# A gated recurrence as a pipeline over groups, and a spread of linear attention on ScalarE

## The edit

Recurrence: the loop over passes of two groups becomes a list of 13 slots over single groups. In slot g, VectorE takes u of group g+1 out of PSUM, makes the moments of group g+4's input, the variances of group g-1's output, the taps of g+1 and the recurrence of g; the other engines are ordered to match. Buffers of most tiles go from two to one, those of the gate to three. The mean square comes from VectorE's moments, inverse roots from a power on GpSimd, which also scales the input; the fourth tap with its biases is made by ScalarE straight from PSUM; TensorE sums twice the input (a product with a doubled identity) and the bias (a product with one row of ones) into the bank of the output product; ScalarE applies the layer norm from there. The first load of X has a semaphore of its own. The loops are unrolled.

Linear attention: of the four spreads of a group the last is made by ScalarE, as eight copies of 128x128 with a scale; the bias sum of the group before, which frees the bank of the dense product, stands between VectorE's two pairs of spreads, and its variances follow in the same slot.

The diff without the lines of the recurrence that are taken out (they stand above) and without most declarations:

```diff
-        sp.dma_start(X[:, s, :], a["x"][s].rearrange("b t d -> t b d")).then_inc(loaded["x"], 16)
+        sp.dma_start(X[:, s, :], a["x"][s].rearrange("b t d -> t b d")).then_inc(loaded["x" if c else "x_first"], 16)
...
+        turn_bank, u_bank, gate_bank, abc_bank, out_bank = bank[0], bank[1], bank[2], bank[3:6], bank[6:8]
+        twice, half = m.sb("twice", [P, P]), m.sb("half", [P, GB])
+        one_row, bias_row = m.sb("one_row", [1, P]), m.sb("bias_row", [1, GB, D])
...
+        u, conv = m.sb("u", [P, GB, PAD + T]), m.sb("conv", [P, GB, T])
+        gate, us = [m.sb(f"gate{n}", [P, N]) for n in range(3)], m.sb2("us", [P, N])
+        a, b, c = m.sb("a", [P, N]), m.sb("b", [P, N]), m.sb("c", [P, N])
...
+        SLOTS = range(-4, GROUPS + 1)
+        CONSTS = 6
...
+            def roots(g):
+                pool.wait_ge(moments_ready, g + 1)
+                if g:
+                    pool.wait_ge(xn_ready, g)
+                steps.done(pool.tensor_tensor(mean_sq[:], xmv[:, :, 0], xmv[:, :, 0], ALU.mult))
+                steps.wait()
+                steps.done(pool.tensor_tensor(mean_sq[:], mean_sq[:], xmv[:, :, 1], ALU.add))
+                steps.wait()
+                steps.done(pool.tensor_scalar(mean_sq[:], mean_sq[:], 1e-6, None, ALU.add))
+                steps.wait()
+                pool.tensor_tensor(rrms[:], mean_sq[:], half[:], ALU.pow).then_inc(rrms_ready, 1)
+
+            def scaled(g):
+                pool.wait_ge(rrms_ready, g + 1)
+                if g >= 2:
+                    pool.wait_ge(turned, g - 1)
+                pool.tensor_tensor(xn[g % 2][:], inputs(g), over_last(rrms[:], D), ALU.mult).then_inc(xn_ready, 1)
+
+            def shifts(g):
+                p = g % 2
+                pool.wait_ge(var_ready, g + 1)
+                if g >= 2:
+                    pool.wait_ge(x_ready, g - 1)
+                steps.done(pool.tensor_scalar(neg_mean[:], mv[p][:, :, 0], -1.0, None, ALU.mult))
+                steps.done(pool.tensor_scalar(vare[:], mv[p][:, :, 1], LN_EPS, None, ALU.add))
+                steps.wait()
+                steps.done(pool.tensor_tensor(rstd[p][:], vare[:], half[:], ALU.pow))
+                steps.wait()
+                pool.tensor_tensor(shift[p][:], neg_mean[:], rstd[p][:], ALU.mult).then_inc(shift_ready, 1)
+                pool.wait_ge(shift_ready, g + 1)
+
...
+            pool.tensor_copy(bias_row[:], w["out_b"][0:1, :].unsqueeze(1).to_broadcast([1, GB, D])).then_inc(consts_ready, 1)
+            pool.wait_ge(consts_ready, CONSTS)
+            for g in SLOTS:
+                if live(g + 4):
+                    roots(g + 4)
+                if live(g - 1):
+                    shifts(g - 1)
+                if live(g + 4):
+                    scaled(g + 4)
...
+            def activated(g):
+                act.wait_ge(conv_ready, g + 1)
+                if g >= 2:
+                    act.wait_ge(y_ready, g - 1)
+                act.activation(by_seq(us[g % 2][:]), conv[:], ACT.Silu).then_inc(us_ready, 1)
+
+            def begin(g):
+                act.wait_ge(u_ready, g + 1)
+                if g:
+                    act.wait_ge(us_ready, g)
+                act.activation(conv[:], by_seq(u_bank[:]), ACT.Identity, bias=first_b[:], scale=w["conv_w"][:, PAD:PAD + 1]).then_inc(begun, 1)
+                if g >= 3:
+                    act.wait_ge(y_ready, g - 2)
+                act.activation(gate[g % 3][:], gate_bank[:], ACT.Silu, bias=w["in_b"][:, 1:2]).then_inc(gate_ready, 1)
+
+            def coefficients(g):
+                act.wait_ge(params_ready, g + 1)
+                if g:
+                    act.wait_ge(y_ready, g)
+                act.activation(a[:], abc_bank[0][:], ACT.Sigmoid, bias=w["param_b"][:, 0:1])
+                act.activation(b[:], abc_bank[1][:], ACT.Tanh, bias=w["param_b"][:, 1:2])
+                act.activation(c[:], abc_bank[2][:], ACT.Sigmoid, bias=w["param_b"][:, 2:3]).then_inc(abc_ready, 1)
+
+            def take_xn(g):
+                act.wait_ge(turned, g + 1)
+                if g >= 2:
+                    act.wait_ge(in_ready, g - 1)
+                act.activation(xnT[g % 2][:], turn_bank[:], ACT.Copy, scale=w["norm_w"][:]).then_inc(xnT_ready, 1)
+
+            def norm(g):
+                act.wait_ge(shift_ready, g + 1)
+                for s in range(GB):
+                    last = act.activation(X[:, g * GB + s, :], out_bank[g % 2][:, s * D:(s + 1) * D], ACT.Identity, bias=shift[g % 2][:, s:s + 1], scale=rstd[g % 2][:, s:s + 1])
+                last.then_inc(x_ready, 1)
+
...
+            for g in SLOTS:
+                if live(g):
+                    activated(g)
+                if live(g + 1):
+                    begin(g + 1)
+                if live(g):
+                    coefficients(g)
+                if live(g + 3):
+                    take_xn(g + 3)
+                if live(g - 1):
+                    norm(g - 1)
...
+            def out_product(g):
+                pe.wait_ge(y_ready, g + 1)
+                for s in range(GB):
+                    last = pe.matmul(out_bank[g % 2][:, s * D:(s + 1) * D], y[:, cols(s)], w["out_w"][:], start=False, stop=(s == GB - 1))
+                last.then_inc(out_ready, 1)
+
+            def parameters(g):
+                pe.wait_ge(us_ready, g + 1)
+                if g:
+                    pe.wait_ge(abc_ready, g)
+                for k in range(3):
+                    last = pe.matmul(abc_bank[k][:], w["param_w"][:, k * D:(k + 1) * D], us[g % 2][:], start=True, stop=True)
+                last.then_inc(params_ready, 1)
+
+            def turn(g):
+                pe.wait_ge(xn_ready, g + 1)
+                if g:
+                    pe.wait_ge(xnT_ready, g)
+                for s in range(GB):
+                    last = pe.transpose(turn_bank[:, cols(s)], xn[g % 2][:, s, :], ident[:])
+                last.then_inc(turned, 1)
+
+            def project(g):
+                pe.wait_ge(xnT_ready, g + 1)
+                if g:
+                    pe.wait_ge(u_ready, g)
+                    pe.wait_ge(gate_ready, g)
+                pe.matmul(u_bank[:], w["in_w"][:, 0:D], xnT[g % 2][:], start=True, stop=True)
+                pe.matmul(gate_bank[:], w["in_w"][:, D:2 * D], xnT[g % 2][:], start=True, stop=True).then_inc(in_ready, 1)
+
+            def residual(g):
+                if g >= 2:
+                    pe.wait_ge(x_ready, g - 1)
+                pe.matmul(out_bank[g % 2][:], twice[:], inputs(g), start=True, stop=False)
+                pe.matmul(out_bank[g % 2][:], one_row[:], bias_row[:], start=False, stop=False)
+
+            pe.wait_ge(consts_ready, CONSTS)
+            pe.wait_ge(loaded["x_first"], 16)
+            for g in SLOTS:
+                if g == -2:
+                    pe.wait_ge(loaded["x"], 16 * (GROUPS // 2 - 1))
+                if live(g - 1):
+                    out_product(g - 1)
+                if live(g):
+                    parameters(g)
+                if live(g + 3):
+                    turn(g + 3)
+                if live(g + 2):
+                    project(g + 2)
+                if live(g):
+                    residual(g)
...
+            def taken(g):
+                dve.wait_ge(in_ready, g + 1)
+                if g:
+                    dve.wait_ge(conv_ready, g)
+                dve.tensor_scalar(u[:, :, PAD:], by_seq(u_bank[:]), w["in_b"][:, 0:1], None, ALU.add).then_inc(u_ready, 1)
+
+            def moments(g):
+                if g:
+                    dve.wait_ge(moments_ready, g)
+                for s in range(GB):
+                    last = dve.bn_stats(xstats[:, s, :], X[:, g * GB + s, :])
+                seq.done(last)
+                seq.wait()
+                if g:
+                    dve.wait_ge(rrms_ready, g)
+                for s in range(GB):
+                    last = dve.bn_aggr(xmv[:, s, :], xstats[:, s, :])
+                last.then_inc(moments_ready, 1)
+
+            def variances(g):
+                dve.wait_ge(out_ready, g + 1)
+                if g:
+                    dve.wait_ge(var_ready, g)
+                for s in range(GB):
+                    last = dve.bn_stats(stats[:, s, :], out_bank[g % 2][:, s * D:(s + 1) * D])
+                seq.done(last)
+                seq.wait()
+                if g >= 2:
+                    dve.wait_ge(shift_ready, g - 1)
+                for s in range(GB):
+                    last = dve.bn_aggr(mv[g % 2][:, s, :], stats[:, s, :])
+                last.then_inc(var_ready, 1)
+
+            def convolve(g):
+                dve.wait_ge(u_ready, g + 1)
+                dve.wait_ge(begun, g + 1)
+                for k in range(PAD):
+                    if k:
+                        seq.wait()
+                    last = dve.scalar_tensor_tensor(conv[:], u[:, :, k:k + T], w["conv_w"][:, k:k + 1], conv[:], ALU.mult, ALU.add)
+                    if k < PAD - 1:
+                        seq.done(last)
```

(127 more changed lines are left out.)

34 lines of the change are left out of this document (19 added, 15 removed).

## The computation

```python
# block 1: gated recurrence (norm_w, in_b, ... are inputs)
proj = rmsnorm(x, norm_w) @ in_w + in_b            # 128 -> 256
u, gate = proj[..., :D], proj[..., D:]
u = silu(causal_conv(u, conv_w, conv_b))           # 4 taps along time, each feature by itself
params = u @ param_w + param_b                     # 128 -> 384
a, b, c = sigmoid(params[..., :D]), tanh(params[..., D:2*D]), sigmoid(params[..., 2*D:])
state[t] = a[t] * state[t-1] + b[t] * u[t]         # along time
y = (c * state + skip * u) * silu(gate)
y = x + (y @ out_w + out_b)                        # the block adds x once more: 2x + ...
x = layernorm(y)

# block 2: linear attention over a context of 120 positions, 16 heads of depth 8
qh, kh, vh = split(layernorm(x @ wq)), split(layernorm(ctx @ wk)), split(layernorm(ctx @ wv))
qp, kp = relu(qh) + 1e-6, (relu(kh) + 1e-6) * mask
att = (qp @ (kp.T @ vh)) / (qp . sum(kp) + 1e-6)
out = att.transpose(heads, positions).reshape(...) @ dense_w + dense_b
x = layernorm(x + layernorm(out))
```

## Baseline

| | before |
|---|---|
| median of the runs | 1521.77 us |
| profiled execution, its own time | 1521.65 us |
| its span | 1519.9 us |
| mean granted TensorE clock | 0.872 |
| busy: TensorE, VectorE, ScalarE, GpSimd | 1198.1, 913.4, 844.6, 686.0 us |

### One profiled run, no edit

The page is one execution under the profiler, slowest core; times in us unless marked ns, Lnnn a source line. Parts: engine busy times, 40 slices in busy tenths (PEclk is TensorE's granted clock), DMA queues, the critical chain, the costliest instruction groups (busy, mean ns, idle before and its releaser), DMA issues. The chain is left out here.

```text
span 1519.9 us, 23360 instructions
## 1 busy us (share of the span) xinstructions
PE 1198.1 (79%) x7864; PEld 992.0 (65%) x7864; DVE 913.4 (60%) x1993; ACT 844.6 (56%) x1674; POOL 686.0 (45%) x615
## 2 busy tenths in 40 slices
PE   3444588757089257886899999999999799999997
PEld 1222478646089245665577877787787688888885
DVE  1566478862145446986255666666666387868665
ACT  4555476432067136885466666666665465555554
POOL 0000268632700520112355665665566457777765
PEclk9666699885589658998799999999999699999999
DMA  8600000002121231000000000000000043344431
GB/s 152 185 0 0 0 1 1 1 1 69 54 74 43 58 86 23 1 1 1 1 1 1 1 2 2 1 2 1 1 2 2 7 144 125 121 129 125 127 124 60
DMA packets 70482, 65.68 MB, mean 43 GB/s; under 512 B 16696, under 2 KB 49378, under 8 KB 70242
## 3 DMA queue, kind: packets, MB, share of 16 engines
q1 hardware_dynamic: 66114, 59.57, 13.7%
q0 software_dynamic: 2048, 4.20, 0.9%
q10 hardware_dynamic: 2208, 0.47, 0.2%
HBM read 54.38 MB, written 9.83 MB: 42 GB/s over the span
## 5 line engine op out<-in xcount | busy, mean ns | idle before, releaser
L1975 POOL TENSOR_TENSOR t_hidden_part<-t_hidden,t_hidden_part 128x512 fp32r<-128x512 f32 x136 | 175.8, 1294 | 93.2 <-ACT t_hidden_part L2025 92.6
L2045 ACT ACTIVATE t_act_gate<-t_bank 128x512 f32<-128x512 f32 x136 | 81.0, 595 | 100.2 <-PE t_bank L2095 100.1
L2282 DVE TENSOR_TENSOR t_bank<-t_act_gate,t_bank 128x512 f32<-128x512 f32 x128 | 88.9, 694 | 65.7 <-PE t_bank L2095 34.9
L2095 PE MATMUL t_bank<-t_xT_high,t_wT_high 128*128 128x512 f32 x272 | 108.5, 399 | 0.4
L2095 PE MATMUL t_bank<-t_xT_low,t_wT_high 128*128 128x512 f32 x272 | 106.9, 393 | 0.0
L2095 PE MATMUL t_bank<-t_xT_high,t_wT_low 128*128 128x512 f32 x272 | 106.6, 392 | 0.0
L2289 DVE TENSOR_TENSOR t_hidden<-t_bank,t_combine 128x512 f32<-128x512 f32 x128 | 88.3, 690 | 4.1
L578 PE MATMUL la_bank<-L_xattn_dense_w,la_spread 128*128 128x128 f32 x512 | 70.6, 305 | 24.7 <-DVE la_res L681 24.7
L2025 ACT ACTIVATE t_hidden_part<-t_hidden 128x512 fp32r<-128x512 f32 x136 | 84.9, 624 | 7.9 <-DVE t_hidden L2289 7.4
L1470 POOL TENSOR_TENSOR L_xattn_Wkv<-L_xattn_Wkv,sa_top 128x960 f32<-128x960 f32 x32 | 57.3, 1791 | 67.9 <-DVE sa_top L1739 67.9
L2095 PE MATMUL t_bank<-t_hidden_part,t_wT_high 128*128 128x512 f32 x272 | 86.3, 398 | 0.3 <-POOL t_hidden_part L1975 0.3
(11 more groups left out here) (397 smaller groups left out, 3442.4 us busy)
## 6 DMA issues: line engine op xcount, KB each, us to landing
t_combine<-weights_of SPq DMA_DIRECT2D x256, 128.0 KB, 2.9
sorted_x<-t_zeros SPq DMA_DIRECT2D x1, 2496.0 KB, 10.2
t_x_in<-sorted_x SPq DMA_DIRECT2D x3, 768.0 KB, 6.6
sorted_y<-t_y_out SPq DMA_DIRECT2D x3, 768.0 KB, 3.6
X<-in_x SPq DMA_DIRECT2D x4, 512.0 KB, 8.3
L_ffn_fc<-in_L_ffn_expert_fc SPq DMA_DIRECT2D x1, 2048.0 KB
L_ffn_proj<-in_L_ffn_expert_proj SPq DMA_DIRECT2D x1, 2048.0 KB
out<-X SPq DMA_DIRECT2D x8, 256.0 KB, 3.2
```

Of the source, the lines that this page charges most:

```text
L1975: pool.tensor_tensor(parts[1][u % (LAG1 + 1)][:], hidden[u % 4][:], parts[0][u % (LAG1 + 1)][:], ALU.subtract).then_inc(hidden_ready, 1)
L2045: act.activation(act_gate[u % 2][:], gate_bank[u % 2][:], ACT.Silu).then_inc(act_ready, 1)
L2095: done = pe.matmul(dst[:], weights[k], moving[l], start=(first and n == 0), stop=(last and n == 2))
L2282: dve.tensor_tensor(dst[:], act_gate[u % 2][:], up_bank[u % 2][:], ALU.mult).then_inc(product_ready, 1)
```

## A guess before measuring

The prediction took a closed loop through TensorE, ScalarE and VectorE to set the recurrence's slot, and TensorE's busy time to limit linear attention. Sum: 1521.8 - 30 - 10 = 1482 us, range 1466 to 1500 us.

## Timing with the edit

New time over old: 0.9659, so faster.

The changed kernel takes 1469.7 us (median of 4 runs, 1466.76 to 1470.7) against 1521.39 us; the ratio is 0.9659, 95% interval 0.9646 to 0.9672. The run with the profile has a span of 1465.0 us (before 1519.9) and a mean granted clock of 0.888 (before 0.872).

A forecast was written before the change was run, and what follows sets the result against it.

The forecast's parts named there:

- closed loop: Recurrence slot: output product, next group's parameter products, ScalarE's a, b and c, VectorE's recurrence follow in turn; 11.1 us.
- handovers and a part at low clock: Recurrence slot: handover and a part at low clock make about 12 us of a slot; eight slots are 96 us.
- the 2.08 us of the output product: Recurrence slot: TensorE's time for the output product, counted as 2.08 us at the start of the loop.
- VectorE's own work: Recurrence slot: recurrence, taps, two sets of statistics and u, some 10.3 us, close behind the loop's 11.1 us.
- An earlier start: Start of the recurrence: it begins two or three us earlier, counted within the 30 us gained.
- 151 us for four passes: Recurrence before the change: passes of 37.65 us for two groups each, four passes some 151 us.
- filling, slots and draining: Changed recurrence: eight slots, filling and the last group's norm take 124 us, against 151 us before.
- The 22 us for filling and 6 us for the last norm: Ends of the recurrence pipeline: filling costs some 22 us, the last group's norm 6 us.
- the bound: Linear attention: TensorE is busy 26.59 of 30 us, so a group of about 16 us shortens by little over a tenth.
- The wait that the prediction named: Linear attention: TensorE loses most of its 24.7 us wait for the bias sum; 1.2 us a group counted in all.
- The way to the other side: Recurrence: TensorE at low clock, GpSimd's passes holding VectorE up, slots of 19 us, 1526 us; chance of slower 0.03.

## Review

### Why the prediction was right, and which terms missed

The forecast was 1482 us in 1466 to 1500 us, a gain of 40 us; the median is 1469.7 us and the gain 51.7 us. The main cause: in the recurrence the engines now work on different groups at the same time, and a group takes 11.6 us instead of 18.8 us; in linear attention TensorE's wait for the bias sum fell from 24.7 to 4.7 us and VectorE does a quarter less of the spreads, and a group takes 13.6 us instead of 16.4 us. By the two traces that is 35.4 us and 19.7 us, by a profiled execution that was 3 us faster than the median. With the recurrence changed alone the kernel took 1492.7 us, 28.5 us under the kernel before, and the other 23.0 us came with linear attention. The same code behind both blocks takes 1175.8 to 1179.9 us in these kernels, so the split between the two is not known more finely than that.

**The slot of the recurrence.** The prediction took the slot from a closed loop: y, output product, parameter products, activations, recurrence. It added the steps up to 11.1 us and put the slot at 12 us with handovers and a part at low clock. Measured 11.6 us. The loop was right: in a slot with its products at full clock its steps take 1.00, 2.74, 1.9 and 4.2 us, 9.90 us in all, in the next slot, mostly at the low one, 1.87, 4.62, 1.9 and 4.2 us, 12.65 us in all, with VectorE busy 8.1 us in both. One of its terms was not what it was taken for: the 2.08 us of the output product is its time at the low clock, at full clock it is 1.16 us. So 11.1 us lies between the two levels, and that the mean of the slots came out near 12 us is in part luck. VectorE's own work was added up to 10.3 us where its terms give 10.1; the changed kernel's slots with both sets of statistics show 9.3 to 9.8 us. Swapping two items on TensorE and moving the norm on ScalarE, with the same work on every engine, brought the slot to 10.3 us and the kernel to 1458.8 us; part of that went with the granted clock, 0.91 instead of 0.85 from the first scan to the last; at full clock a slot of like work took 10.10 us instead of 10.55, so by an estimate from these two the clock has more than half of the 1.3 us. The Trainium skill says, under "PSUM — Partial Sum Buffer", section "Engine vs sequencer instructions", that the queues of ScalarE, VectorE and GpSimd are strictly first in, first out; the trace agrees: with the parameter products moved ahead alone, the activation, whose input was ready, stood behind a norm that waited 3.88 us for GpSimd's shift, and the kernel took 1484.1 us.

**What the clock does to the slot.** As the loop runs through TensorE's products, its clock is part of the slot; between the two levels, 1.2 and 2.4 GHz, the parameter products of one group took 4.71 us in a slot mostly at the low one and 2.74 us in a slot at the high one. The changed recurrence is the same code in four of the kernels, and from the first scan to the last it took 80.0 us at a mean granted clock of 0.87 over that stretch, and 81.5, 81.9 and 83.8 us at 0.85, 0.83 and 0.84. "TensorE: Matmul & The Clock Gate" of the Trainium skill, section "What's actually happening", has the clock default to the low level and rise with activity: by that rule, the fuller pipeline would keep more of the high level, and the trace agrees, 0.87 where TensorE is busy 46.39 of 60 us against 0.73 where it was 31.16. Among kernels with the same recurrence the busy time does not order the clock: in the same 60 us it was 0.91 with 44.68 us busy and 0.82 with 45.87.

**An earlier start.** The prediction had the recurrence start two or three us earlier, as only the first load of the input is waited for. The step failed: the first scan starts at 39.6 us, before at 39.2 us. The first statistics do start at 14.2 us, ahead of the 14.7 us at which the old kernel had all its input, but the way to the first scan goes through GpSimd's four small passes, its scaling and the slots of the groups behind. That the gain of the recurrence came out at 35.4 us by the traces, not 30, has another reason. The time before was counted as 151 us for four passes, but to the first transpose of the next block it is 169.1 - 14.7 = 154.4 us; and filling, slots and draining were put at 124 us where 133.7 - 14.7 = 119 us were measured. The 22 us for filling and 6 us for the last norm in that sum were read from no row; measured are 24.9 us up to the first scan, seven distances of 11.6 us, and 12.6 us behind the start of the last scan.

**Linear attention.** Here a term was mis-sized: 1.2 us a group was forecast, 10 us in all, and 2.8 us a group was measured, 19.7 us in all. The step that failed is the bound: as TensorE is busy 26.59 of 30 us in one stretch, a group was held to get shorter by not much more than a tenth. It missed in two ways. That stretch is one of the densest: over the seven distances between reciprocals TensorE was busy 92.4 of 114.8 us, 13.2 us of each 16.4, which leaves 3.2 us and not 1.9. And its busy time at a granted clock of 0.87 was taken as fixed work: after the change the clock was 0.95 over the seven distances, and the same instructions were busy 12.2 us a group, the dense products alone 62.3 us instead of 70.6 us, 1.0 us less in each group. The wait that the prediction named and then cut down to that bound, 24.7 us in eight groups ahead of those products, fell to 4.7 us. Both parts of the change shorten it: with the fourth spread back on VectorE the distance was 14.8 us (1476.1 us), with the bias sum back at the head of the slot 14.1 us (1474.4 us), with neither 16.4 us. The two overlap: 1.6 and 2.3 us alone, 2.8 us together. VectorE's work has a part in it as well: with the fourth spread back on it the wait was down to 3.7 us, but VectorE was busy 14.0 us of 14.8 us in a group. With both in, TensorE is busy 13.60 of 13.60 us in two of the seven groups and ScalarE 13.50 in three.

**The way to the other side.** The strongest way to a slower kernel, a slot of 19 us from a low clock and GpSimd's new passes, did not come; the clock rose from 0.73 to 0.87 (60 to 120 us). The 1526 us given for it do not follow from the prediction's own terms either: eight slots of 19 us and 28 us of filling and last norm against 151 us, less the earlier start and the 10 us of linear attention, come to some 1538 us. GpSimd does hold VectorE up, but by less than a microsecond a pass and in few slots: beside GpSimd's scaling one scan of the eight takes 1.94 us, the others 1.22, and two of the products ahead of a scan take 1.2 us, the others 0.68.

**The residual on TensorE.** It costs TensorE about 2 us a group (1.02 and 1.12 us for its two products at full clock) and lies behind the products on which others wait. Back on VectorE, 1.4 us of work there, the group took 12.5 us instead of 11.6 and the kernel 1476.3 us; the granted clock was 0.78 instead of 0.87, and what the clock and what the work cost was not separated.

### What to carry to other kernels

In a pipeline with engines in fixed order, look for closed loops from one group to the next, through single buffers and through neighbours in a queue: the longest loop sets the slot unless one engine's own work is longer, and an item moved out of one loop may close another, as the parameter products did (13.8 us) before the norm was moved too (10.3 us). An item that waits late belongs behind one that is ready. A loop through TensorE gets longer as its clock falls (9.9 us at full clock and 12.65 us mostly at the low one here), so compare slots at a like clock before crediting an edit. And do not take a busy time of TensorE from one dense stretch, or at a granted clock below 1.0, as its floor: here it was 13.2 us a group before and 12.2 us after, for the same instructions.

### What the runs showed of the hardware

GpSimd's passes over 128x4 values are dear where they are powers: 1.03 us, and up to 1.51 us beside VectorE, against 0.20 us for a product that runs alone. Passes of VectorE and GpSimd that run side by side stretch each other. In the changed kernel the same spread, 128x1024, takes 1.22 us at least and 2.31 us at most, and GpSimd's passes of linear attention over 512 values on 120 or 128 partitions about 1.27 or 2.25 us. A timeline of the kernel with the fourth spread back has both cases, the first spread with GpSimd idle, the later two with GpSimd's passes beside them:

```profile
184.60 1.21 DVE L811 TENSOR_TENSOR la_spread<-la_att,la_own_run 128x1024 f32<-128x1024 f32 x1
...
193.74 2.25 POOL L550 TENSOR_TENSOR la_kn<-la_kn,L_xattn_gamma_row 120x512 f32<-120x512 f32 x1
...
195.38 3.91 DVE L811 TENSOR_TENSOR la_spread<-la_att,la_own_run 128x1024 f32<-128x1024 f32 x2
...
196.06 2.14 POOL L552 TENSOR_TENSOR la_kn<-la_kn,L_xattn_beta_row 120x512 f32<-120x512 f32 x1
```

The sum of the two alone, about 1.2 + 1.0 to 1.3 us, is near what each takes beside the other. The Trainium skill ("SBUF — State Buffer", section "Who interferes with whom") calls the port pair that the two engines share an exclusive lock; taking turns in this way fits the trace. No run here took GpSimd's work away, so it is not shown that the lock is the cause.

ScalarE's eight copies of 128x128 for the fourth spread take about 3.5 us in all (27.8 us in eight groups), where VectorE makes the same in 1.2 to 2.3 us: ScalarE is not faster at it, but it had room, busy 11.01 us of 16.4 in a group of the kernel before.
